# States of VectorE's C products in the decays' PSUM bank, and layer norm statistics on ScalarE

**Profiler page.** How to read it: one execution, slowest core, us unless ns; L and a number is a source line. 1 busy time by engine, 2 the same in 40 slices (tenths; PEclk the granted TensorE clock), 3 DMA queues, 4 the chain that set the end, 5 groups by cost and what they waited for, 6 DMA issues and landing times.

```text
span 5531.6 us, 139169 instructions
## 1 busy us (share of the span) xinstructions
PE 4796.2 (87%) x51012; PEld 3435.7 (62%) x51012; DVE 4955.4 (90%) x7075; ACT 4058.8 (73%) x7812; POOL 4541.5 (82%) x3464
## 2 busy tenths in 40 slices
PE   5788888988888988888989888989888988898876
PEld 3566666666666666666666666666666666666653
DVE  3999999999999999999999999999999999999972
ACT  3677777877777777777877777777777777777752
POOL 2988888888888888888888888888888888888870
PEclk8899999999999999999999999999999999999986
DMA  3211222221212221212221222221212221221100
GB/s 112 71 63 42 70 68 74 70 66 42 74 64 74 70 67 41 74 64 74 71 67 40 74 64 74 74 70 34 77 64 70 74 74 38 70 69 66 62 9 11
DMA packets 114693, 350.19 MB, mean 63 GB/s; under 512 B 13057, under 2 KB 14849, under 8 KB 113921
## 3 DMA queue, kind: packets, MB, share of 16 engines
q1 hardware_dynamic: 114048, 341.51, 19.0%
HBM read 323.64 MB, written 17.83 MB: 62 GB/s over the span
## 4 chain that ended last, share of the span: by engine, by line
PE 46%; DVE 18%; issue 15%; POOL 11%; ACT 7%; DVEq 1%; POOLq 0%; ACTq 0%
POOL ring L300 7%; PE ps L1066 7%; PE ps L1114 6%; DVE ring L1454 5%; PE ps L1096 5%; PE ps L982 4%; PE ps L957 4%; POOL ring L309 4%; PE ps L1134 3%; PE ps L1010 3%; DVE nmax L1489 3%; ACT ps L462 3%; DVE ring L1439 2%; DVE tmp L1423 2%; PE ps L1021 1%
## 5 line engine op out<-in xcount | busy, mean ns | idle before, releaser
L300 POOL TENSOR_TENSOR ring<-du,bc 128x512 f32<-128x512 f32 x2048 | 2741.9, 1356 | 577.7 <-PE ps L1066 352.3
L1454 DVE TENSOR_TENSOR_SCAN ring<-ps,ring 128x512 f32<-128x512 f32 x2048 | 2456.7, 1211 | 201.2 <-POOL ring L300 103.1
L462 ACT ACTIVATE ps<-delta,a_neg 128x254 f32<-128x254 f32 x4096 | 1761.5, 468 | 326.9 <-DVE ring L1454 320.9
L309 POOL TENSOR_TENSOR ring<-ring,bc 128x512 f32<-128x512 f32 x1280 | 1776.5, 1394 | 232.5 <-DVE ring L1454 230.6
L1066 PE MATMUL ps<-ident,ring 128*128 128x128 f32 x8192 | 1103.7, 282 | 73.7 <-DVE ring L1439 43.1
L1066 PEld LDWEIGHTS ps<-ident,ring 128*128 128x128 f32 x8192 | 962.9, 145 | 193.5 <-issue 119.1
L1439 DVE TENSOR_TENSOR ring<-ring,bc 128x512 f32<-128x512 f32 x768 | 755.4, 987 | 3.4
L592 ACT ACTIVATE probs_mem<-ps 128x768 f32<-128x768 f32 (+1 forms) x512 | 455.9, 911 | 176.0 <-PE ps L1010 174.4
L1134 PE MATMUL ps<-w_in,xt_a 128*128 128x256 f32 x2048 | 488.8, 394 | 12.8 <-DVE hc L1582 8.1
L1114 PE MATMUL ps<-xt_a,w_in 128*128 128x256 f32 x2048 | 476.6, 386 | 7.1 <-DVE hc L1582 4.1
L1096 PE MATMUL ps<-w_outp,yz 128*128 128x512 f32 x1024 | 462.5, 599 | 18.7 <-ACT yz L526 18.7
(11 more groups left out here) (136 smaller groups left out, 6362.2 us busy)
## 6 DMA issues: line engine op xcount, KB each, us to landing
w_in<-in_w_in SPq DMA_DIRECT2D x256, 512.0 KB, 3.7
bc<-bc_rows SPq DMA_DIRECT2D x256, 512.0 KB, 4.1
x_new<-in_x SPq DMA_DIRECT2D x32, 512.0 KB, 6.2
x_res<-in_x SPq DMA_DIRECT2D x32, 512.0 KB, 5.5
enc<-in_ctx SPq DMA_DIRECT2D x64, 256.0 KB, 5.3
out<-x_att SPq DMA_DIRECT2D x32, 512.0 KB, 2.8
w_outp<-in_w_outp SPq DMA_DIRECT2D x1, 2048.0 KB, 8.0
bc_rows<-bc_sb SPq DMA_DIRECT2D x32, 32.0 KB, 1.5
```

The lines of the kernel that those rows point to most:

```text
L300: nc.gpsimd.tensor_tensor(ring[:, s % RING, :].rearrange("p (n t) -> p n t", n=2), du[:, q % 2, (ic % 2) * NT:(ic % 2 + 1) * NT].rearrange ...
L309: nc.gpsimd.tensor_tensor(ring[:, s % RING, :], ring[:, s % RING, :], bc[:, s % RS, 2:4, :].rearrange("p a t -> p (a t)"), ALU.mult).then_ ...
L462: nc.scalar.activation(ps[:, s % DAR, (n % 2) * NT:(n % 2 + 1) * NT].rearrange("p (b t) -> p b t", b=GB)[:, :, 1:T], delta[:, ic, :].rearr ...
L1454: nc.vector.tensor_tensor_scan(ring[:, s % RING, :], ps[:, s % DAR, :], ring[:, s % RING, :], 0.0, ALU.mult, ALU.add).then_inc(h_done, 1)
```

**Timings so far.**

| | before |
|---|---|
| time, median of 3 | 5537.23 us |
| the profiled execution's own time | 5533.42 us |
| its span | 5531.6 us |
| VectorE busy | 4955.4 us (90%) |
| TensorE busy | 4796.2 us (87%) |
| GpSimd busy | 4541.5 us (82%) |
| ScalarE busy | 4058.8 us (73%) |
| mean granted TensorE clock | 0.964 |
| chain that ended last | PE 46%, DVE 18%, issue 15%, POOL 11%, ACT 7% |

**Reference program.**

```python
def _layernorm(x, axis=-1, eps=1e-05):
    m = jnp.mean(x, axis=axis, keepdims=True)
    v = jnp.var(x, axis=axis, keepdims=True)
    return (x - m) / jnp.sqrt(v + eps)
...
        dt = jax.nn.softplus(jnp.einsum('blr,ir->bli', ts, dt_proj_w) + dt_proj_b)
        A = -jnp.exp(A_log)
        dA = jnp.exp(dt[..., None] * A[None, None])
        dBx = (dt * uT)[..., None] * Bm[:, :, None, :]

        def combine(c1, c2):
            a1, b1 = c1
            a2, b2 = c2
            return (a2 * a1, a2 * b1 + b2)
        _, hstates = jax.lax.associative_scan(combine, (dA, dBx), axis=1)
        y = jnp.einsum('blin,bln->bli', hstates, Cm) + D * uT
...
    x = x + _L0_attn_ref(_layernorm(x, axis=-1), ...)
    x = x + _L0_xattn_ref(_layernorm(x, axis=-1), ctx_2048, ...)
    x = x + _L0_ffn_ref(_layernorm(x, axis=-1), ...)
```

**Patch.** A scan whose C product VectorE makes writes its states over the decays in PSUM instead of into the ring; the product reads them there and writes the ring slot. This overwrites the zero columns, so ScalarE writes them anew before the next decays of that bank, and it waits for the product first. Sums for two of the layer norms come from accumulators of the additions that make their inputs on VectorE, and for the third from a pass on ScalarE; ScalarE makes the squares with an accumulator, and the variance. Sets of short copies on VectorE go. All five orders of work are written anew.

```diff
             def decays(g, s):
...
+                if (s - DAR) % SG in DVE_C:
+
+                    reached(act, hcd_done, g * NDC + dvc(s - DAR + 1) if s >= DAR else (g - 1) * NDC + dvc(s - DAR + SG + 1))
+                    nc.scalar.copy(ps[:, s % DAR, :].rearrange("p (k t) -> p k t", t=T)[:, :, 0:1],
+                                   zeros[:].rearrange("p (k o) -> p k o", o=1)).then_inc(da_reset, 1)
                 act.wait_ge(h_done, g * SG + s + 1)
...
+            def total(j, b):
+                act.wait_ge(x_in, (j + 1) * 16)
+                nc.scalar.activation(x_new[:, b, :], x_new[:, b, :], ACT.Identity,
+                                     accum_out=ln_sum["a"][:, b:b + 1]).then_inc(ln_stat["a"], 1)
+
+            def squares(use, g, b):
+
+                i = g * GB + b
+                if use == "a":
+                    reached(act, yz_done, (g - 1) * NI)
+                    reached(act, gate_done, g * NQ)
+                    if b:
+                        act.wait_ge(ln_aggr["a"], i)
+                src = {"a": x_new, "t": x_res, "e": x_att}[use]
+                act.wait_ge({"a": ln_stat["a"], "t": x1_done, "e": x2_done}[use], i + 1)
+                nc.scalar.activation({"a": ps[:, PS_B, :], "t": ps[:, PS_ATT + b, :], "e": enc[:]}[use], src[:, b, :], ACT.Square,
+                                     scale=-float(H), bias=ln_sum[use][:, b:b + 1],
+                                     accum_out=ln_var[use][:, b:b + 1]).then_inc(ln_aggr[use], 1)
+
+            def variance(use, g, b):
+                act.wait_ge(ln_aggr[use], g * GB + b + 1)
+                nc.scalar.activation(ln_rs[use][:, b:b + 1], ln_var[use][:, b:b + 1], ACT.Identity,
+                                     scale=1.0 / H ** 3, bias=eps[:]).then_inc(ln_eps[use], 1)
...
             def step_size(j, q):
 
                 reached(act, du_done, (j - 1) * NQ + q + 1)
+                reached(act, da_done, ((j - 1) * SG + 2 * RS * (q + 1)) * 2)
...
-                nc.vector.tensor_copy(held[:], neg_half[:, 0:1])
-
-            def norm_stats(use, g, b, src):
-                i = g * GB + b
-                nc.vector.bn_stats(ln_st[use][:, b, :], src[:, b, :]).then_inc(ln_stat[use], 1)
-                dve.wait_ge(ln_stat[use], i + 1)
-                hold()
-                nc.vector.bn_aggr(ln_mv[use][:, b, :], ln_st[use][:, b, :]).then_inc(ln_aggr[use], 1)
-                dve.wait_ge(ln_aggr[use], i + 1)
-                nc.vector.tensor_scalar(ln_rs[use][:, b:b + 1], ln_mv[use][:, b, 1:2], EPS, None, ALU.add).then_inc(ln_eps[use], 1)
+                nc.vector.tensor_copy(held[:, 0:1], neg_half[:, 0:1])
...
-                nc.vector.tensor_scalar(ln_nm[use][:, b:b + 1], ln_mv[use][:, b, 0:1], ln_rs[use][:, b:b + 1], -1.0,
+                nc.vector.tensor_scalar(ln_nm[use][:, b:b + 1], ln_sum[use][:, b:b + 1], ln_rs[use][:, b:b + 1], -1.0 / H,
                                         ALU.mult, ALU.mult).then_inc(ln_shift[use], 1)
...
             def times_c(g, s):
                 dve.wait_ge(h_done, H0 + 1 + g * SG + s)
-                nc.vector.tensor_tensor(ring[:, s % RING, :], ring[:, s % RING, :],
+                nc.vector.tensor_tensor(ring[:, s % RING, :], ps[:, s % DAR, :],
...
             def scan(g, s):
                 dve.wait_ge(da_done, (g * SG + s + 1) * 2)
                 dve.wait_ge(dbx_done, g * SG + s + 1)
-                nc.vector.tensor_tensor_scan(ring[:, s % RING, :], ps[:, s % DAR, :], ring[:, s % RING, :], 0.0,
+                state = ps[:, s % DAR, :] if s in DVE_C else ring[:, s % RING, :]
+                nc.vector.tensor_tensor_scan(state, ps[:, s % DAR, :], ring[:, s % RING, :], 0.0,
                                              ALU.mult, ALU.add).then_inc(h_done, 1)
...
-                nc.vector.tensor_tensor(x_res[:, b, :], ps[:, PS_ATT + b, :], x_res[:, b, :], ALU.add).then_inc(x1_done, 1)
-
-            def mixer_stats(g, b):
-                dve.wait_ge(x1_done, g * GB + b + 1)
-                hold()
-                norm_stats("t", g, b, x_res)
-
-            def experts_stats(g, b):
-                dve.wait_ge(x2_done, g * GB + b + 1)
-                hold()
-                norm_stats("e", g, b, x_att)
...
+                nc.vector.scalar_tensor_tensor(x_res[:, b, :], ps[:, PS_ATT + b, :], 1.0, x_res[:, b, :], ALU.mult, ALU.add,
+                                               accum_out=ln_sum["t"][:, b:b + 1]).then_inc(x1_done, 1)
...
                     nc.vector.scalar_tensor_tensor(x_att[:, b, :], ps[:, PS_ATT + 2, :], b_ct[:], x_res[:, b, :],
-                                                   ALU.add, ALU.add).then_inc(x2_done, 1)
+                                                   ALU.add, ALU.add, accum_out=ln_sum["e"][:, b:b + 1]).then_inc(x2_done, 1)
```

```diff
                 if cur:
                     scan(g, 1)
-                if p2:
-                    shift("e", g - 2, 1)
-                if cur:
                     times_c(g, 1)
-                if p1:
-                    y_step(g - 1, 7)
                 if cur:
                     scan(g, 2)
                     scan(g, 3)
-                if nxt:
-                    x_stats(j, 0)
-                if cur:
                     scan(g, 4)
+                    times_c(g, 4)
+                    soft_step(4, g, 1)
                     scan(g, 5)
```

More of the change, by code:

```diff
@@ L218, in context @@
             def context(i):
-                reached(sp, enc_used, i)
+                reached(sp, ln_aggr["e"], i)
                 sp.dma_start(enc[:], ctx_d[i]).then_inc(enc_in, 16)
@@ L624, in iteration @@
                     decays(g, 3)
-                    soft_exp(g, 2)
-                    soft_one(g, 2)
+                    gate_raw(g, 3)
                     decays(g, 4)
-                    gate_raw(g, 3)
-                    decays(g, 5)
+                if nxt:
+                    total(j, 1)
                 if p1:
                     y_back(g - 1, 7)
+                if nxt:
+                    squares("a", g + 1, 0)
+                if cur:
+                    decays(g, 5)
+                    decays(g, 6)
                 if p2:
@@ L634, in iteration @@
                 if cur:
-                    decays(g, 6)
+                    decays(g, 7)
+                if p1:
+                    squares("t", g - 1, 0)
+                    variance("t", g - 1, 0)
+                if cur:
+                    soft_exp(g, 2)
+                    decays(g, 8)
+                    decays(g, 9)
                 if p2:
                     experts_x(g - 2, 1)
+                if nxt:
+                    squares("a", g + 1, 1)
                 if cur:
-                    decays(g, 7)
+                    decays(g, 10)
+                    skip_term(g, 2)
+                if p1:
+                    attention_x(g - 1, 0)
+                    squares("t", g - 1, 1)
+                if cur:
+                    decays(g, 11)
+                if p1:
+                    attention(g, p2, 0, "qk", 0)
                 if p2:
                     router_exp(g - 2)
+                if nxt:
+                    variance("a", g + 1, 0)
                 if cur:
-                    decays(g, 8)
-                    soft_ln(g, 2)
+                    decays(g, 12)
+                    soft_one(g, 2)
+                if p1:
+                    attention(g, p2, 0, "qk", 1)
+                    attention(g, p2, 0, "qk", 2)
+                if nxt:
+                    variance("a", g + 1, 1)
                 if p2:
@@ L677, in iteration @@
                 if nxt:
+                    x_norm(j, 1)
+                if cur:
+                    decays(g, 17)
+                    soft_ln(g, 2)
+                if p1:
+                    variance("t", g - 1, 1)
+                if nxt:
+                    x_copy(j, 0)
+                if cur:
+                    decays(g, 18)
+                if nxt:
                     x_copy(j, 1)
                 if cur:
+                    decays(g, 19)
                     y_back(g, 0)
[L681 to L685, removed]
+                    decays(g, 20)
+                    skip_term(g, 3)
+                    decays(g, 21)
+                    decays(g, 22)
                 if nxt:
@@ L691, in iteration @@
                 if cur:
-                    decays(g, 19)
+                    decays(g, 23)
+                    decays(g, 24)
                 if p1:
@@ L696, in iteration @@
                 if cur:
-                    decays(g, 20)
-                    decays(g, 21)
-                    skip_term(g, 3)
+                    decays(g, 25)
                 if p1:
@@ L702, in iteration @@
                 if cur:
-                    decays(g, 22)
-                    decays(g, 23)
+                    decays(g, 26)
                 if p1:
@@ L708, in iteration @@
                 if cur:
[L709 to L712, removed]
+                    decays(g, 27)
                 if p1:
```

(170 more changed lines are left out.)

411 lines of the change are left out of this document (167 added, 244 removed).

**Predicted.** VectorE bounds the kernel; losing 475 us, it falls to about 139 us a group, leaving TensorE's 147.5 us as floor. At 92 to 93% that gives 159 to 160 us; 159.5/165 times 5537 is 5350 us, range 5240 to 5490.

**Effect.** Change in run time: -5.3%.

The changed kernel takes 5250.85 us against 5535.23 us, both the median of four executions. One of the four executions of the changed kernel was in a slow state (8652.53 us, mean granted clock 0.832), so the ratio is taken without it, from 5223.07, 5245.87 and 5255.84 us. That ratio is 0.9469, with a 95% interval from 0.943 to 0.9508, so the kernel is 5.3% faster. The profiled execution took 5223.07 us, with a mean granted clock of 0.976 (0.964 before).

What follows compares the result with a forecast made beforehand.

Steps and rivals of the forecast that it cites:

- VectorE bounds the kernel before the change: Steady group of two batches before the change: VectorE busy for 153.88 of 165 us, TensorE close behind with 147.48.
- a C product falls to about 680 ns, 236 us in sum: VectorE's 768 C products: from a mean of 987 ns to about 680 with one PSUM operand, saving 236 us.
- The sum had nothing for GpSimd: Forecast's engine terms: work leaves VectorE and reaches ScalarE, TensorE's stays; GpSimd's 141.75 us a group got no change.
- VectorE loses 475 us in all: VectorE: C products 236 us, statistics passes 131, short copies 48, aggregates and epsilon 60; 14.6 us for each group.
- ScalarE gets about 400 us: ScalarE: 64 sums, 192 squares, 192 variances and 768 resets, about 12 us for each group, bringing it to 138 us.
- the resets' wait costs up to 3 us for each group: ScalarE: a reset and two exponentials start only when the C product has ended; up to 3 us lost each group.
- The feared late decays: ScalarE delivers decays late at most of 24 C products: 17 us a group, about 5610 us; chance of slower 0.10.
- TensorE alone as the floor, at 147.5 us for each group: TensorE's work stays, VectorE falls to about 139 us; TensorE at 92 to 93% gives groups of 159 to 160 us.

**Why the prediction was right, and where it was not.**

**The main cause.** The kernel is 5.3% faster (5250.85 us against 5535.23 us) because VectorE's C products no longer read two SBUF operands, and so no longer wait for GpSimd operations under way. With only the states put back into SBUF, and all else of the change kept, the kernel took 5509.36 us: 258 of the 284 us are gone. With the resets taken out as well it took 5454.0 us, so the net gain of the PSUM part is 203 us. The statistics are worth less: with them alone back on VectorE it took 5305.07 us, 54 us more. With both undone and only the new orders kept it took 5542.1 us, no faster than before, so the orders only serve the two parts. TensorE's granted clock rose from 0.964 to 0.976, but that doesn't give the shorter time by itself: with a product of 32 columns on two SBUF operands added ahead of each C product, which waits behind GpSimd, the clock stayed at 0.975 and the kernel took 213 us longer.

**That VectorE bounds the kernel before the change: right.** VectorE's busy time for each group of two batches fell from 154.0 to 144.0 us, and the group from 165.5 to 155.0 us. It was 93% busy before and after, and time put back on it made the kernel longer in every run.

**That a C product falls to about 680 ns, 236 us in sum: right.** It fell from a mean of 987 to 687 ns, 228 us in sum, and its longest in a steady stretch from 1778 to 692 ns. The reason given, waiting behind GpSimd, was shown with a product of only 32 columns and two SBUF operands, added 768 times: it took 684 ns on average, 628 of the 768 ended 44 to 54 ns behind the end of the GpSimd operation under way when they began, and the kernel took 213 us longer (5463.98 us). In the kernel before, 349 of the 768 C products waited in this way. The Trainium skill's page "SBUF — State Buffer", in its section on the two separate sides of SBUF, has the shared port pair as an exclusive lock, held for the whole instruction, which a VectorE operation with two SBUF inputs needs as well as a GpSimd operation that reads SBUF. By that rule a short operation waits as long as a full one, and the trace agrees: 684 ns for 32 columns against a shortest of 178 ns. Six of the 768 waited for more than one GpSimd operation, up to 4423 ns, and why is open.

**What was left out: GpSimd.** The sum had nothing for GpSimd, whose busy time fell by 230 us, from 4541.5 to 4311.4 us, with no instruction less. With the states back in SBUF it was 4612.8 us. How much of the gain hangs on that is told roughly by that product of 32 columns: it brought VectorE to 4983.9 us of busy time, nearly the 4998.4 us of the kernel with the states in SBUF, but left GpSimd at 4302.4 us, and cost 213 us instead of 258. So most of the loss comes without GpSimd's longer operations. That the other 45 us are theirs is not shown, as ScalarE's waits for C products ahead of the resets differed too (420 us against 360, and 187 in the changed kernel). A maximum from PSUM of 528 ns ahead of each C product, without waits behind GpSimd, added 292 us to VectorE's busy time and cost 149 us; the product of 32 columns added 367 us and cost 213. Why a microsecond of VectorE costs half a microsecond or a little more was not isolated.

**That VectorE loses 475 us in all: too much.** It lost 338 us. (475 us is 14.8 us for each of 32 groups, not the 14.6 of the forecast.) Listed work of about 468 us did go: 228 us of C products, 130 of the statistics' passes, 47 of copies, 62 of aggregates and the added epsilon. Against that, the waits of other operations with two SBUF operands moved. The sum of `delta` and `lnv` rose from 697 to 1243 ns (70 us in sum), `du` from 696 to 804 ns (14 us) and the small comparisons of the router from 172 to 638 ns (30 us), while `tmp` fell from 1364 to 1151 ns (27 us), the sum of `delta` and `tmp` from 886 to 756 ns (17 us) and a small product of the router from 784 to 175 ns (20 us). That is 50 us more in all. The 2048 scans rose from 1211 to 1215 ns (8 us), and reads of accumulators brought 10 us. The remaining 60 us or so were not traced. Listed times of neighbours overlap, so that a row isn't fully gained when it goes: in the kernel before, a product that starts at 2606.09 us and takes 0.67 us is followed by one that starts at 2606.67.

**That ScalarE gets about 400 us: right in sum.** The sums, squares and variances take 40, 132 and 55 us, the accumulator reads 48 us and the resets 125 us (163 ns each), which is 400 us. The passes took 0.62 to 0.71 us and not 0.81, but each has a read of its accumulator of 0.19 us behind it, which the forecast didn't have. ScalarE's busy time rose by 326 us only, as listed times of neighbours overlap (two exponentials of 468 ns take 0.87 us together), and it stayed off the bound, at 137 of 155 us in a group.

**That the resets' wait costs up to 3 us for each group: within that bound.** With the states in SBUF, resets with their wait cost 55 us over 32 groups, 1.7 us for each, though the C products became 53 us longer in sum with them, so the wait alone wasn't measured. The feared late decays, 17 us for each group and a kernel at 5610 us, did not come: VectorE's two groups of scans waited 193 us for decays over the whole kernel after the change, 99 us more than before, or 3 us for each group.

**The step that missed: TensorE alone as the floor, at 147.5 us for each group.** The forecast had VectorE fall to 139 us and leave TensorE to set the time, at 92 to 93% of a group, which gave 159 to 160 us and 5350 us. Two terms were off. VectorE fell only to 144.0 us, and TensorE's busy time fell to 144.1 us with the same matmuls, while its granted clock in a steady stretch went from 0.98 to 1.00 of 2.4 GHz. So the two engines are level at 93% of 155.0 us, and the forecast was 4.5 us a group too slow. TensorE's 3.4 us explain most of that by the forecast's own sum (144.1 over 0.93 is 155.0 us), but VectorE's 144.0 us give the same, so the sum can't tell which engine set the time. The runs say that VectorE still counts: with the statistics back on it, it was busy for 148.4 us of a group, TensorE for 144.4 as before, and the group took 157.6 us. That the time came inside the range of 5240 to 5490 us, near its lower end, is in part luck, as the order of the two engines was not as forecast. Why the clock rose was not tested. In the kernel before, TensorE was idle for 11% of a group, and after it for 7%; in the kernel with the product of 32 columns it was idle for 10% and its clock in steady groups was 1.00 all the same, so the idle share by itself doesn't explain it.

**What to carry to other kernels.**

Where GpSimd works all the time, the time of a VectorE operation with two SBUF operands depends on GpSimd's operation under way: look at the shortest, median and longest of such a group, and put one operand in PSUM before work is moved to another engine. Here that was worth 203 to 237 us and the statistics' removal 54 to 88 us, by which of the two came first, though both took 230 to 240 us off VectorE on paper. A busy time of TensorE read at a granted clock below 1.00 is no floor: multiply it by the clock first (147.5 x 0.98 is 144.6 us, and 144.1 was measured). The clock isn't all of it, as TensorE was busy for 145.6 and 145.9 us of a group in the two kernels with work added to VectorE, with the clock at 1.00 too. When two engines end up level, a busy share doesn't say which of them sets the time.

**What was not expected of the hardware.**

- A product of 32 columns with two SBUF operands takes 684 ns on average beside a busy GpSimd, as much as a product of 512 columns with one operand in PSUM (678 ns in the same run), and up to 4423 ns (762 of the 768 took at most 1324 ns).
- Full products of two SBUF operands make GpSimd's operations longer (1386 against 1284 ns), while small ones, which wait as long, do not (1276 ns).
- Scans that write their states to PSUM over their own decays take 1216 ns in the changed kernel, those that write to SBUF 1215 ns.
- ScalarE's read of an accumulator is an instruction of its own of 189 ns behind the 711 ns of the square; VectorE's takes 81 ns.
